# A gated cross-attention and expert kernel: loads, constants and statistics of the prologue in another order

### What does this kernel compute?

```python
def reference(x, ctx, mask, g_x, g_f, ...):
    # cross attention, 16 heads of 8: queries from layernorm(x), keys and values from ctx
    k = einsum('bkhd,ed->bkhe', ctx, Wk); q = einsum('bqhd,ed->bqhe', layernorm(x), Wq)
    v = einsum('bvhd,ed->bvhe', ctx, Wv)
    product = where(mask == 0, -1e20, einsum('bqhd,bkhd->bhqk', q, k)) / sqrt(8)
    out = einsum('bhqv,bvhd->bqhd', softmax(product), v) @ Wo.T + bo
    x = x + tanh(g_x) * out
    # one shared and one of 8 routed experts, on h = layernorm(x) * gamma + beta, ternary weights
    top = argmax(softmax(h @ router_w.T))
    return x + tanh(g_f) * (shared(h) + prob(top) * expert[top](h))
```

### Which lines change?

- **Loads.** X comes in nine transfers, of 4, 4, 8, 8, 8, 8, 8, 8 and 8 batches. SP issues the context of quad 0 first, then the first two pieces of X, Wo, g_x, g_f, the third piece of X, the context of quad 1 (which waits for the transposes of quad 0), the six transfers of `ctxq`, bo, rw, gamma and beta, and then the rest. ACT issues only Wq, Wk, the mask and Wv. The mask has a semaphore of its own, so `wq_bd` and `wk_bd` wait for Wq and Wk alone.
- **Zeroing.** DVE zeroes `ctxq`, `pairsel` and `vm` as its first three instructions; POOL zeroes only the one padding column of `kbd`.
- **Statistics.** DVE gathers batches 0 to 3 before anything else but the zeroing, 4 to 7 after the scales of the first, and then four batches a step in steps 0 to 13. Quads 0 and 1 get their square root from ACT; for the 14 others POOL computes `(var + eps) ** -0.5` in steps 1 to 14 (`guess_root`, one addition and one power), after `split_max`. DVE makes their scales in steps 3, 7 and 15 (quads 2 and 3, 4 to 7, 8 to 15), from that value instead of a reciprocal. The loop no longer has a square root on ACT.
- **Constants.** `woT`, `RWT`, `bo` and `wv_bd` are made at the end of step 0 and `WVO` in step 1, in bank 7 of PSUM; PE's two transposes stand in step 0, the matmul in step 1, and `weigh(0)` in step 2 waits for `WVO` to be copied.
- **PE's prologue.** The transposes of the context stand before the matmul for `MT`; `keep_busy` is 4, 2 and 2 matmul groups long instead of 6, 6, 4 and 2.
- **POOL.** One part of `pairsel` is made before the first keys are expanded, two after, and `own` and the small constants after that; `build_lists` is cut into six parts in steps 4 to 9 instead of whole in step 0.

```diff
@@ SP
+            load_ctxp(0)
             load_x(0)
-            load_ctxp(0)
             load_x(1)
-            sp.wait_ge(ctx_zeroed, 1)
-            load_ctx(0, 0)
+            sp.dma_start(wo_sb[:], ...); sp.dma_start(gx[:], ...); sp.dma_start(gf[:], ...)
             load_x(2)
             load_ctxp(1)
+            sp.wait_ge(zeroed, 1)
+            load_ctx(0, 0)
+            sp.dma_start(bo[:], ...); sp.dma_start(rw[:], ...); sp.dma_start(gamma[:], ...); sp.dma_start(beta[:], ...)
             for c in range(3, XC):
                 load_x(c)
             load_ctx(1, 1)
@@ POOL
+            def guess_root(q):
+                pool.wait_ge(guess_in, q - 1)
+                of = slice(q * QB, (q + 1) * QB)
+                step(nc.gpsimd.tensor_tensor(ve[:, of], mv[:, of, 1], eps[:], ALU.add))
+                nc.gpsimd.tensor_tensor(rstd[:, of], ve[:, of], mhalf[:], ALU.pow).then_inc(guessed, 1)
...
-                if b < B:
+                if b == 0:
+                    split_max(b)
+                    add_bias(b)
+                elif b < B:
                     add_bias(b)
                     split_max(b)
-                if b == 0:
-                    build_lists()
+                if 1 <= b <= 14:
+                    guess_root(b + 1)
+                if 4 <= b < 10:
+                    build_lists(b - 4)
@@ DVE
+            nc.vector.memset(ctxq[:], 0.0).then_inc(zeroed, 1)
+            nc.vector.memset(pairsel[:], 0.0).then_inc(zeroed, 1)
+            nc.vector.memset(vm[:], 0.0).then_inc(zeroed, 1)
+            gather_stats(0, QB)
+            add_eps(slice(0, QB), 1)
...
-            scales(slice(0, FIRST), 1)
-            dve.wait_ge(w_in, 16 * N_W)
...
+            scales(slice(0, QB), 1)
+            gather_stats(QB, 2 * QB)
+            add_eps(slice(QB, 2 * QB), 2)
+            scales(slice(QB, 2 * QB), 2)
...
-                if t < 4:
-                    gather_stats(FIRST * (2 * t + 1), min(FIRST * (2 * t + 3), B))
-                if t == 3:
-                    add_eps(slice(FIRST, B), 2)
-                if t == 4:
-                    scales(slice(FIRST, B), 2)
+                batches, quads = STATS.get(t, (None, None))
+                if batches:
+                    gather_stats(*batches, guess_in)
+                if quads:
+                    scales(slice(quads[0] * QB, quads[1] * QB), {2: 3, 4: 4, 8: 5}[quads[0]])
                 if t < B:
                     take_max(t, 1)
...
+                if t == 0:
+                    take_constants()
+                if t == 1:
+                    keep_wvo()
                 if 2 <= t < B + 2:
                     normalise(t - 2)
@@ ACT
+            roots_of(slice(0, QB), 1)
             copy_ctxT(0)
             copy_kp(0)
-            act.wait_ge(stats_ready, 1)
             make_xn(0, 0)
             make_xn(0, 1)
+            roots_of(slice(QB, 2 * QB), 2)
...
-                if t == 3:
-                    roots_of(slice(FIRST, B), 2)
@@ PE
+            transpose_ctx(0)
+            pe.wait_ge(qk_ready, 1)
+            nc.tensor.matmul(PS[:, 1, 0:P], wk_bd, wq_bd, ...).then_inc(MT_psum, 1)
             pe.wait_ge(maskpad_ready, 1)
...
-            transpose_ctx(0)
             pe.wait_ge(MT_copied, 1)
             project_keys(0)
-            keep_busy(6)
+            keep_busy(2)
             pe.wait_ge(kp_copied, 1)
             transpose_x(0)
-            keep_busy(4)
-            pe.wait_ge(bd_ready, 1)
...
+            keep_busy(2)
             pe.wait_ge(xT_copied, 1)
             transpose_ctx(1)
-            keep_busy(2)
-            pe.wait_ge(ctxT_copied, 2)
...
+                if t == 1:
+                    project_values()
+                if t == 0:
+                    transpose_constants()
```

More of the change, by code:

```diff
@@ L28 @@
 NQ = B // QB
-XC = 8
+XSTART = (0, 4, 8, 16, 24, 32, 40, 48, 56)
+XC = len(XSTART)
 QUANT = 14
@@ L195, in build @@
         ctx_in = [sem("ctx_in0"), sem("ctx_in1")]
-        ctx_zeroed = sem("ctx_zeroed")
+        zeroed = sem("zeroed")
+        guess_in, guessed = sem("guess_in"), sem("guessed")
         pool_c, dve_c = sem("pool_step"), sem("dve_step")
@@ L331, in _ @@
             pool.sem_inc(masks_early, 1)
-            step(nc.gpsimd.memset(ctxq[:], 0.0))
-            pool.sem_inc(ctx_zeroed, 1)
-            step(nc.gpsimd.memset(kbd[:], 0.0))
+            step(nc.gpsimd.memset(kbd[:].rearrange("p s j i k -> p (s j i) k")[:, :, SK:SP], 0.0))
             step(nc.gpsimd.tensor_tensor(rowsel[:], headsel[:, 0:GH, 0], headsel[:, GH:2 * GH, 0], ALU.add))
@@ L337, in _ @@
                 step(nc.gpsimd.tensor_tensor(rowsel[:], rowsel[:], headsel[:, g * GH:(g + 1) * GH, 0], ALU.add))
[L338 to L344, removed]
             def expand_keys(b):
@@ L352, in expand_keys @@
                                         rowsel[:].unsqueeze(2).broadcast_to([P, GH, SK]), ALU.mult).then_inc(kbd_ready, 1)
-            for b in range(QB):
-                expand_keys(b)
-            step(nc.gpsimd.memset(pairsel[:], 0.0))
+            pool.wait_ge(zeroed, 2)
             pairs = pairsel[:].rearrange("p g i k -> p (g i) k")[:, :, 0:SK]
@@ new lines, in _ @@
+            pairs_of_part(0)
+            for b in range(QB):
+                expand_keys(b)
+            for part_ in range(1, PARTS):
+                pairs_of_part(part_)
+            pool.sem_inc(pairs_ready, 1)
+            step(nc.gpsimd.memset(own[:], 1.0))
+            for c in range(CH):
+                band(own[:, c], [[-SP, GH], [0, HD]], CR * c, SK - 1 - CR * c, 1)
+            for t, value in ((mhalf, -0.5), (eps, EPS), (threehalf, 1.5), (minus, -1.0), (var_scale, 1.0 + EPS), (var_add, EPS * EPS), (zeroq, 0.0)):
+                step(nc.gpsimd.memset(t[:], value))
@@ L504, in gather_stats @@
                     ins = nc.vector.bn_aggr(mv[:, b, :], st[:, b, :])
-                step(ins)
+                if signal is None:
+                    step(ins)
+                else:
+                    ins.then_inc(signal, 1)
             def add_eps(of, nth):
@@ L841, in make_xn @@
             def make_xn(q, pair):
-                if q == 2:
-                    act.wait_ge(stats_ready, 2)
+                if q in STATS_FOR and pair == 0:
+                    act.wait_ge(stats_ready, STATS_FOR[q])
                 if pair == 0:
@@ L905, in _ @@
             copy_xT(0)
+            copy_ctxT(1)
+            make_xn(1, 0)
             act.wait_ge(w_in, 16 * N_W)
@@ L1021, in _ @@
             pe.wait_ge(masks_early, 1)
-            keep_busy(6)
-            pe.wait_ge(qk_ready, 1)
-            nc.tensor.matmul(PS[:, 1, 0:P], wk_bd[:].rearrange("p h d -> p (h d)"),
-                             wq_bd[:].rearrange("p h d -> p (h d)"), start=True, stop=True).then_inc(MT_psum, 1)
+            keep_busy(4)
             def transpose_x(q):
```

130 lines of the change are left out of this document (74 added, 56 removed), and 3 rows, old and new, of the table STATS.

### What does the profiler show before the change?

How to read it: one execution, slowest core, us unless ns; L and a number is a source line. 1 busy time by engine, 2 the same in 40 slices (tenths; PEclk the granted TensorE clock), 3 DMA queues, 4 the chain that set the end, 5 groups by cost and what they waited for, 6 DMA issues and landing times.

```text
span 583.8 us, 22049 instructions
## 1 busy us (share of the span) xinstructions
PE 533.3 (91%) x8243; PEld 438.6 (75%) x8244; DVE 434.6 (74%) x1245; ACT 309.2 (53%) x686; POOL 374.4 (64%) x842
## 2 busy tenths in 40 slices
PE   3869999999999999999999999998889899989991
PEld 1347777878778788888888888886558888888881
DVE  3269666788888889888777777777857777777771
ACT  1415555555555556666565565443136666666660
POOL 7653465476777777877867867767604656565564
PEclk9868999999999999999999999999789999999997
DMA  6900431110211202202202102000221222222210
GB/s 169 244 9 5 135 101 39 57 56 23 67 36 45 72 12 70 72 12 71 62 21 71 55 28 64 13 17 29 85 47 52 67 58 70 69 67 64 71 56 10
DMA packets 53578, 34.61 MB, mean 59 GB/s; under 512 B 6034, under 2 KB 50910, under 8 KB 53488
## 3 DMA queue, kind: packets, MB, share of 16 engines
q1 hardware_dynamic: 47104, 24.38, 15.7%
q0 software_dynamic: 4352, 8.53, 4.4%
q10 hardware_dynamic: 2032, 0.46, 0.4%
HBM read 24.22 MB, written 9.65 MB: 58 GB/s over the span
## 4 chain that ended last, share of the span: by engine, by line
PE 53%; issue 18%; POOL 12%; DVE 10%; DMA 2%; ACT 1%; POOLq 1%; SPq 1%; ACTq 0%; DVEq 0%
PE PS L1108 12%; POOL out L474 9%; PE PS L1078 8%; PE PS L1061 8%; PE PS L1091 7%; PE PS L1048 5%; PE PS L1135 4%; DVE nm L554 2%; DVE rinv L562 2%; POOL rows L434 2%; DVE st L501 2%; PE PS L1069 1%; PE PS L1042 1%; POOL carrier L464 1%; DMA mask_i<-in_mask 1%
## 5 line engine op out<-in xcount | busy, mean ns | idle before, releaser
L894 ACT ACTIVATE shared<-PS 104x768 f32<-104x768 f32 x128 | 103.6, 809 | 62.4 <-PE PS L1091 62.2
L554 DVE TENSOR_REDUCE nm<-PS 128x8 f32<-128x616 f32 x128 | 102.2, 799 | 37.8 <-PE PS L1061 32.0
L1078 PE MATMUL PS<-xT,kbd 32*104 32x128 f32 x1536 | 117.9, 285 | 0.0
L1061 PE MATMUL PS<-kbd,xT 32*128 32x308 f32 x512 | 103.8, 482 | 0.0
L474 POOL DMA_INDIRECT out<-res,tin x72 | 75.0, 1042 | 30.3 <-issue 30.3
L1078 PEld LDWEIGHTS PS<-xT,kbd 32*104 32x104 f32 x1536 | 90.8, 167 | 0.1
L562 DVE RECIPROCAL rinv<-PS 128x128 f32<-128x128 f32 x64 | 61.3, 957 | 25.8 <-PE PS L1108 24.9
L434 POOL DMA_INDIRECT rows<-X,pos_i x64 | 66.0, 1031 | 17.7 <-issue 7.5
L1091 PEld LDWEIGHTS PS<-moving,pairsel 128*104 128x104 bf16 x768 | 56.3, 128 | 15.3 <-issue 12.5
L1091 PE MATMUL PS<-moving,pairsel 128*104 128x128 bf16 x768 | 66.9, 223 | 0.0
L405 POOL CAST nm<-nm 128x16 bf16<-128x16 f32 x64 | 13.3, 208 | 77.4 <-DVE nm L554 77.3
(11 more groups left out here) (202 smaller groups left out, 1093.1 us busy)
## 6 DMA issues: line engine op xcount, KB each, us to landing
ctxq<-in_ctx SPq DMA_DIRECT2D x32, 154.0 KB
tin<-rows SPq DMA_DIRECT2D x72, 66.0 KB, 1.8
X<-in_x SPq DMA_DIRECT2D x8, 512.0 KB, 7.1
ctxp<-in_ctx SPq DMA_DIRECT2D x16, 154.0 KB
ctxq<-in_ctx SPq DMA_DIRECT2D x16, 104.0 KB
ctxq<-in_ctx SPq DMA_DIRECT2D x16, 102.0 KB
out<-res,tin POOLq DMA_INDIRECT x72, 2.3
w2n<-in_ew SPq DMA_DIRECT2D x1, 1024.0 KB, 6.0
```

The costliest lines, as they stand in the source:

```text
L554: nc.vector.tensor_reduce(nm[:, b % 2, 2 * u * GH:2 * (u + 1) * GH].rearrange("p (g i) -> p g i", g=2), PS[:, 0:2, 0:GK].rearrange("p g (i ...
L894: nc.scalar.activation(PT[:, b % 2, 2 * u:2 * u + 2, :], PS[0:CR, 2 + 2 * u:4 + 2 * u, 0:CH * P], ACT.Exp, scale=float(1.0 / np.sqrt(HD))) ...
L1061: ins = nc.tensor.matmul(PS[:, v, 0:GK].rearrange("p (i k) -> p i k", k=SK), xT[r, q % 2, j * P:(j + 1) * P], kbd[r, q % 2, j, :, 0:SK], s ...
L1078: nc.tensor.matmul(PS[0:CR, 2 + g, c * P:(c + 1) * P], kbd[r, q % 2, j].rearrange("p i k -> p (i k)")[:, c * CR:(c + 1) * CR], xT[r, q % 2 ...
```

### What were the times without the change?

| what | us |
|---|---|
| three executions | 582.95, 587.7, 588.3 |
| their median | 587.7 |
| span of the profiled execution, first to last instruction | 583.8 |
| PE busy | 533.3 |
| DVE busy | 434.6 |
| POOL busy | 374.4 |
| ACT busy | 309.2 |

### Faster or slower?

Change in run time: -1.0%.

| | median us | lowest to highest | runs |
|---|---|---|---|
| before | 587.5 | 582.95 to 593.16 | 20 |
| changed | 581.52 | 576.95 to 586.37 | 20 |

The ratio is 0.9898, interval 0.9876 to 0.992: 1.0% faster, 6 us. The forecast was 580.5. The profiled execution of the changed kernel took 580.08 us, measured as the medians are, and has a span of 578.3, so some 1.8 us lie outside the span. That also tells what the profiled span of before, 583.8, stood for: an execution of about 585.6, 1.9 us better than its median. The profiled execution of the changed kernel was 1.4 us better than its own. Three of the changed kernel's twenty runs, 585.6 to 586.4 us, count as a slower state of the chip, and the other seventeen lie between 576.95 and 584.09.

A forecast was written before the change was run, and what follows sets the result against it. PE was taken to bound the whole span, so only time before about step 6 could be won: 13.2 us gained less 2.2, 1.6 and 2.5 gives 6.9, and 587.7 less 6.9 is 580.8, rounded 580.5; range 573 to 588.

The forecast's parts named there:

- one of the prediction's own signs of being wrong: Wrong if the first mask is later than 19 us, clock 0.50 after 30, or PE idle over 0.3 in steps 4-13.
- First mask: Prologue: first mask matmul at about 16.6 us instead of 24.81, saving 8.2 us.
- the mask's landing at 9.0: Prologue: the mask lands at 9.0 us and is waited for, so memsets faster than forecast win nothing.
- Steps 0 to 2: Step 0 ends at 22.7 us; quad 2's context arrives at 31.5 instead of 43.5, gaining 12 us (10.4 to 13).
- I expect the full level from about step 1: PE's clock at the full level from about step 1, since the new order leaves no gap over 1.3 us after 10.5.
- Steps 2 to 6: Four steps take 24.15 us instead of 25.4, gaining another 1.25; quad 3's context 1.1 late; 13.2 gained at step 6.
- Steps 7 to 10: Given back: 2.2 us in steps 7 and 8 on POOL, 1.6 at step 10 for quad 4's context.
- Steps 12 to 15: Statistics and scales on DVE lose 1.0 us in step 12, 0.2 in 13, 1.3 in 15: 2.5 in all.
- Sum: Whole kernel: 13.2 gained less 2.2, 1.6 and 2.5 given back leaves 6.9 us saved.
- The low clock through steps 1 to 3: Rival: PE stays at the low clock in steps 1 to 3, 4 us less gain, 584.5; chance 0.15.
- GpSimd exposed in every step: Rival: POOL's new pair is not hidden in steps 1 to 14, costing 19.6 us: 6.4 slower, 594; chance 0.05.
- POOL and the loads give way: Rival: lists and pair fit, lateness of steps 7, 8, 10 is absorbed; 12.2 saved, 575.5; chance 0.25.

The follow-up runs named there:

- number 10: The changed kernel with the first part of the pair selector made behind the four key expansions; 580.29 us, ratio 0.987.
- number 12: The changed kernel itself, timed once more on another chip beside three other kernels; 581.15 us, ratio 0.9854.
- number 2: The changed kernel with the context of quad q+1 issued ahead of the ctxq pieces of quad q; 574.38 us, ratio 0.9788.
- number 4: The changed kernel with statistics back in steps 0 to 3, square root on ACT, none of it on GpSimd; 579.07 us, ratio 0.9868.
- number 5: The changed kernel with GpSimd computing the power of each quad twice, same result; 585.6 us, ratio 0.9978.
- number 3: The changed kernel with quad 2's context issued after X's fifth piece and later contexts ahead of the previous quad's ctxq pieces; 574.02 us, ratio 0.9774.
- numbers 9: The changed kernel with contexts early, list parts in steps 1, 2, 5, 6, 9, 10, and powers in eight instructions instead of fourteen; 572.56 us, ratio 0.9721.
- number 8: The changed kernel with the load order of number 3 and the statistics of number 4; 576.75 us, ratio 0.9842.
- number 7: The changed kernel with the load order of number 3 and the list parts in steps 1, 2, 5, 6, 9, 10; 573.85 us, ratio 0.9762.
- numbers 11: The changed kernel with four edits: contexts early, lists apart, powers for several quads at once, first selector part later; 570.1 us, ratio 0.9683.

### Why was the prediction right?

Time, range and sign were right, and so was the outline of the reason: gain in the prologue and steps 0 to 2, partly given back by loads and GpSimd in steps 3 to 15. One premise, the clock, was wrong in two places, and one of the prediction's own signs of being wrong came up: the clock was at 0.50 after 30 us. That the time still fits owes something to luck, as the steps show:

- **First mask.** Forecast 16.6, measured 15.88. The memsets on DVE took 2.62, 0.58 and 0.70 us, 3.9 in all, 0.85 ns an element for `ctxq`, where GpSimd's rate had it; `pairsel` ran as 624 four-byte elements instead of 1248. The bound that I put in the mask's landing at 9.0 was wrong: the row of `maskneg` starts at 8.56 without a wait, and in number 10 at 7.47, also without one. What stood there instead was the blocked addition of 1.25 us, which the forecast did not have at all; number 10 shows it. Two errors, of at least 1.5 and of 1.1 us, with opposite signs: that part of the agreement is luck. No run takes the edits of the prologue apart, so how the 8.9 us divide between the statistics, the constants and the zeroing is argued and not shown.
- **Steps 0 to 2.** Step 1 forecast at 22.7, measured 22.00; the context of quad 2 forecast at 31.5, with a wait of the DMA that the old kernel never had, measured 32.14 with a wait of 2.27 us. Gain 11.3 against 12. The clock was not as forecast: "I expect the full level from about step 1" failed. The mask at 22.00 took 0.70 us, the low pace, and so did the first mask of step 1 in all profiles of this prologue but that of number 12. There the full level was on in step 1 and PE took 5.97 us from that mask to the context, the forecast's 6; in the first profile it took 7.87. It cost little in the end, since PE had to wait for the load either way: in number 12 the faster step 1 brought the context only 1.25 us forward.
- **Steps 2 to 6: the term that was mis-sized.** Forecast 24.15 us and a further gain of 1.25; measured 26.42, a loss of 1.0. The wait for the context of quad 3 was 2.03 where I had 1.1. The rest, some 1.7 us by number 2, is the clock: behind the wait that the same forecast had put into step 2, the granted clock went to 0.50 at 34 us. I had priced the waits for loads at their length alone.
- **Steps 7 to 10.** Forecast 2.2 + 1.6 = 3.8 us given back; measured 3.6 (10.34 less 6.72). The way was partly another: GpSimd's lateness in step 8 reached PE through ACT's copy of the keys, not through the split of the maxima. The working of the forecast does not quite add up here: two pairs of 1.4 and two parts of 0.7, less 0.85 of idle time, are 3.35 us and not 3.5, and the rows give 1.25 us over for step 7, not 1.5. After the wait of 1.73 us in step 10 the clock fell again, and another 1.5 us were gone by step 12 (5.17 left), again unpriced.
- **Steps 12 to 15.** Forecast 2.5 lost, measured 1.5 (24.14 us against 22.65 from step 12 to 16, and number 4 confirms it).
- **Sum.** 6.9 us forecast for the loop and what leads to it; 3.3 in the pair of profiles (3.7 with that of number 12), 6.0 by the medians of twenty. The span of the pair differs by 5.5 us, but 2.3 of these lie behind the last table of tiles, where the profiles scatter by as much. The profile of before was 1.9 us better than its median and that of the changed kernel 1.4, so of what is missing in the pair at most some 0.5 us is explained by that. How much of the 6 us of the medians lies in the loop stays open; that 580.5 and 581.52 are so close is in part luck.
- **The rivals.** The low clock through steps 1 to 3 came about in part: through most of step 1 in the first profile, and again from 34 to 37 us. GpSimd exposed in every step (594) is refuted by the result and by number 5: a second power is hidden in most steps and shows in those with half a root. "POOL and the loads give way" (575.5) did not come of itself. It is what numbers 3 and 9 made of it by moving loads and work: 574.0 and 572.6, each on its own chip.

The rule of the Trainium skill weighed in the forecast ("TensorE: Matmul & The Clock Gate", Part 1: the number of slow matmuls differs between executions of one kernel) is borne out here. The two profiles of the changed kernel differ by 3.3 us at step 2, with the same instructions, and the masks of step 1 ran at 0.70 us in one and 0.43 in the other. By the rule the forecast was to move by 2 to 4 us; the runs of the changed kernel lie 9.4 us apart from lowest to highest, seventeen of the twenty within 7.1. That this spread is the clock is not shown: the 3.3 us at step 2 had shrunk to 0.6 by step 16.

Three questions stay open. How much of the spread between executions is the clock was not measured run by run. What number 3 gains over number 2 and over number 8, and number 7 over number 3, is within what six runs each can't tell. And which edit of the prologue brings how much was not tried.

### What carries over to other kernels?

When a prologue is shortened, ask of every load that the first steps need when it lands, not when it was needed: here all bytes of X stood ahead of 154 KB that PE now wanted 13.6 us sooner (29.87 against 43.45), and three such waits took 6.0 of the 13.4 us won by step 2, the clock behind two of them some 3 more. Behind waits of PE of 1.7 to 4.3 us, and in three profiles behind two waits of 1.0 us together, the clock fell in some executions and cost 1.5 to 3 us more: such a wait is to be priced with it. Work that is spread over the steps of a pipeline belongs in the steps whose engine has room; steps 7 and 8 were full. All four edits together more than doubled the gain (3.2% against 1.0 to 1.5% for the change as it is; 11 us by the medians on one chip, numbers 11 and 12). The order of loads alone reached 2.3%. That lists and powers out of the full steps pay is shown by profiles, where step 16 comes at 113.64, 111.86 and 110.47 us in numbers 3, 7 and 9, and not by the times of each step.

### What did the runs show of the hardware that was not expected?

- **A short DVE instruction can take the time of GpSimd's long one.** The addition at 6.74 us works on 4 columns and took 1.25 us; it ended at 7.99, when GpSimd's select that had started at 6.61 ended. Two more of its kind, at 14.67 and 16.20 us, took 1.29 and 1.28 us beside the other two selects, and took as long in number 10, where these selects still ran beside them. It is not only a matter of selects, as DVE and GpSimd in step 13 show:

```profile
103.42 1.08 DVE L649 TENSOR_TENSOR eqb<-eq,best 128x32 bf16<-128x32 f32 x1
103.76 0.69 POOL L357 TENSOR_TENSOR kbd<-kp,rowsel 128x308 f32<-128x308 f32 x1
```

  The same instruction took 0.19 us in the trace of before. Here it starts beside GpSimd's vm of 103.20 us and ends where the next one of GpSimd, the row shown, ends, within 0.1 us. The reduction before it, at 103.21, ran its 0.18 us beside GpSimd's vm without delay. The Trainium skill states this in "SBUF — State Buffer", section "Who interferes with whom": DVE and GpSimd share a pair of ports, which goes to whoever issues first for the whole instruction, "the other **fully blocks** (not throttle)", and it names the forms that can take part, `copy`, `cast`, `tensor_scalar` and a `tensor_tensor` with both inputs in SBUF, and `tensor_reduce` as one that does not. The rows agree for `tensor_scalar`, `tensor_tensor` and `tensor_reduce`; none here shows `copy` or `cast` held up.
- **GpSimd's power costs 1.02 us for 4 columns and 2.27 for 12**, so three quads in one instruction cost 0.8 us less than in three (numbers 9 and 11).
- **The clock column can't be read ahead of its first change.** The profile gives 1.00 there, while matmuls of 512 columns take 0.45 us; the level has to be told from the pace of the matmuls, as in the rows of 308 columns (0.72 us for two where the column gives 0.50, as in the trace of before at 24.81, and 0.42 where it gives 1.00). In the changed kernel's profile the column reads 1.00 from the start to 33 us, while that pace is the low one up to about 26 us.
